# Mixtures of experts summed in PSUM in a fused eight-step network, with weighed activations and a projection by tiles

## The chip, the core and the metric

The kernel runs on one core of one Trainium2 chip. A core has a matrix engine (TensorE, PE in the rows), VectorE (DVE), ScalarE (ACT), GpSimd (POOL) and a SyncE queue (SP) that issues the transfers. Engines run side by side and wait for each other by semaphores. Matrix products land in PSUM, eight banks P[0] to P[7] of 128 partitions by 512 float32 columns. The metric is the device time of one execution in microseconds; lower is better.

## The reference

Tokens are 8 batches of 56 rows of 256 numbers. Four layers each add a gated attention over a context of 1500 rows and a gated mixture of experts:

```python
x = x + tanh(g_xattn[l]) * attention_l(layernorm(x), ctx, ...)
x = x + tanh(g_ffn[l])   * mixture_l(layernorm(x), ...)

# layer 0: 16 experts of width 176, best 6 of the softmax; a shared expert of width 352
combine = softmax(logits) kept for the best 6
moe_out = sum_e combine[:, e] * ((silu(x @ w1g[e]) * (x @ w1u[e])) @ w2[e])
# layer 1: 16 experts of width 128, best 4, weights made to sum to 1
out = shared / 5 + moe_out * 4 / 5
# layer 2: 8 experts, best 2 made to sum to 1, no shared expert
# layer 3: 8 experts, best 2; the input is scaled: silu(p*(x@g)) * (p*(x@u)), plus a shared expert
```

The attention of layer 1 looks at a window of 9 context rows; its result goes through one projection.

## The kernel before

The work is eight steps in a row: attention 0, mixture 0, the window attention of layer 1, mixture 1, attention 2, mixture 2, attention 3, mixture 3. The order on each engine is written out by hand.

**A mixture** works in units: 27 chunks of 128 hidden columns in layer 0 (CHUNKS, cut by chunk_units so that two of three hold parts of two experts' halves), and 20, 8 and 9 units of width 128 in layers 1 to 3. For one unit TensorE does an *up* (twelve products of 448 columns, 448 being 8 times 56 tokens: gate and up halves, two halves of the input, three passes each, since each operand is split into a leading part and a rest). ScalarE applies silu (L1392 in layer 0, L1436 after), VectorE multiplies by the up half (L1966, L2036), ScalarE rounds the leading part into act_b (L1406, L1442) and VectorE takes the rest (L1968, L2039). Then TensorE does a *down*: the tokens' activations are the stationary operand, in four tiles of 128 tokens, and the down weights wds move, 256 columns a product (L612; L943 in layer 0). VectorE multiplies each token's row by its expert's weight from cw and adds it into acc, which lies in onat (L1989, L2046, four instructions a unit; L1989 runs twelve times for three chunks). At the end residual (L1676) adds the gated sum to x.

TensorE's order is up(u+1), down(u). act_b, sg and wds have two buffers, wus and the ring of layer 0 hold four units. ScalarE makes the leading part of the weights (L1368, L1382, L1373, L1399), GpSimd the rest (L285, L300, L291, L306); SP loads raw weights into wu and wd, four deep.

**Routing** is done by VectorE: scores, the best K, their weights (routing_scores, routing_weights, L1882 to L1935). In layer 3 the probabilities go through DRAM to be spread over all partitions into pb, and scale (L2027) multiplies the gate half before silu.

**Loads for the window step** (14 transfers, some 5 MB) are issued by SP in mixture 0 in one piece (L559), between the seventh and the eighth unit of weights. In mixtures 1 and 2 SP loads four units of both kinds of weights, and then the next attention's first context (1.5 MB), which ScalarE rounds before its first silu (first_context, L1201; then weights_lead).

**The window step** ends in a loop over eight batches b. At b = 6 and 7 there is no more key work for later batches. After the loop TensorE does the out projection, 32 products of 256 columns (L1099, shown as 64 records), then add_banks (L1666) adds both banks to x and the layer norm begins (L1639 to L1646). After mixture 0 TensorE first does absorbed_weights (L974, L978).

## Time and profile before

| | us |
|---|---|
| median of 3 runs | 1774.03 |
| lowest and highest | 1770.74, 1780.41 |
| profiled execution, its own time | 1766.92 |
| its span | 1765.1 |
| mixture 0, first up to first product of absorbed_weights | 403.1 to 557.5 |
| out projection of the window step and its add | 701.3 to 718.3 |
| mixture 1, from its layer norm to its residual's end | 718.3 to 822.5 |
| mixture 2, the same | 1198.4 to 1259.1 |
| mixture 3, the same | 1695.2 to 1760.1 |

The profile is one execution. Busy shares over the whole span mix eight steps; TensorE is busy 89% of it. What a change in one step is worth is read from that step: which engine is idle there, how long, and what ended the idle time. A timeline row gives the start, the length from first start to last end, the engine, the line, the tiles and the count, and in brackets the idle time before it and what ended it.

### The profile page before, as it was taken

To read this page: it belongs to the slowest core of one execution; us is meant where nothing else is said; L and a number is where in the kernel's file an instruction comes from. 1 tells how busy PE (TensorE), PEld (TensorE's weight loads), DVE (VectorE), ACT (ScalarE), POOL (GpSimd) and SP (SyncE) were. 2 spreads that over 40 slices of the span, in tenths; PEclk is the share of its full clock that TensorE was granted. 3 is DMA by queue.
4 is the path that set the end of the run, shared out by engine and by line. 5 is a ranking of instruction groups with operands and counts; after the bars stand their busy time and mean duration, and the time that the engine had idled before them with its cause. 6 is when DMAs were issued, how large, how long until landed. Compare 5 with 4: busy or idle time off the path is not lost. (4 is left out here: it accounts for less than half of the span.)

```text
span 1765.1 us, 37287 instructions
## 1 busy us (share of the span) xinstructions
PE 1578.9 (89%) x14564; PEld 1308.8 (74%) x14564; DVE 1156.0 (65%) x2771; ACT 946.8 (54%) x1560; POOL 504.0 (29%) x498
## 2 busy tenths in 40 slices
PE   5999999976997898698899999966889999999966
PEld 3788888865776556697688888865768888888865
DVE  6787777744555753488677767755666676666746
ACT  3566666644442544354467666643336667655642
POOL 2222222105443840253222222202542333331013
PEclk9999999987998999899999999986999999999978
DMA  4111111009220030233111111002101111100022
GB/s 152 40 41 41 41 41 41 2 2 244 76 75 4 19 89 1 101 99 93 52 52 52 52 52 52 2 25 98 45 36 36 37 36 36 36 2 2 2 61 73
DMA packets 48389, 89.91 MB, mean 51 GB/s; under 512 B 16000, under 2 KB 36528, under 8 KB 44888
## 3 DMA queue, kind: packets, MB, share of 16 engines
q1 hardware_dynamic: 46024, 80.81, 14.4%
q0 software_dynamic: 2192, 6.72, 1.4%
q8 instruction: 117, 1.92, 0.4%
q14 instruction: 56, 0.46, 0.1%
HBM read 87.04 MB, written 0.48 MB: 50 GB/s over the span
## 5 line engine op out<-in xcount | busy, mean ns | idle before, releaser
L252 POOL TENSOR_TENSOR C<-area,C 128x750 fp32r<-128x750 f32 x96 | 171.6, 1807 | 365.7 <-ACT C L1201 365.7
L1257 ACT ACTIVATE area<-P 125x448 f32<-125x448 f32 x384 | 203.6, 541 | 99.2 <-PE P L700 97.5
L612 PE MATMUL P<-C,ws 128*128 128x500 f32 x864 | 217.3, 401 | 16.8 <-POOL C L252 12.7
L612 PEld LDWEIGHTS P<-C,ws 128*128 128x128 f32 x864 | 159.6, 191 | 53.4 <-issue 20.2
L1762 DVE COPY area<-P 125x448 f32<-125x448 f32 x192 | 119.6, 623 | 103.3 <-PE P L700 102.8
L612 PE MATMUL P<-ws,C 128*125 128x256 f32 x1152 | 145.9, 284 | 3.1 <-DVE flags L1617 1.8
L612 PEld LDWEIGHTS P<-ws,C 128*125 128x125 f32 x1152 | 138.3, 186 | 12.0 <-issue 7.5
L718 PE MATMUL P<-area,v 125*32 125x112 f32 x4608 | 143.7, 265 | 2.5 <-ACT hT L1268 2.5
L679 PE MATMUL P<-K,Qm 32*112 32x500 f32 x1728 | 137.6, 415 | 7.5 <-DVE v L1711 4.1
L718 PEld LDWEIGHTS P<-area,v 125*32 125x32 f32 x4608 | 107.4, 111 | 43.0 <-issue 16.9
L612 PE MATMUL P<-hs,wus_a 128*128 128x448 f32 x444 | 118.7, 387 | 12.5 <-POOL wus_b L300 9.7
L1711 DVE COPY v<-P 125x512 f32<-125x512 f32 x144 | 94.0, 687 | 46.9 <-PE P L718 25.0
L278 POOL TENSOR_TENSOR SUP<-h,SUP 128x500 fp32r<-128x500 f32 x48 | 59.7, 1261 | 192.6 <-DVE h L1702 192.6
L1248 ACT ACTIVATE Sk<-Sk,nm 112x1500 f32<-112x1500 f32 x64 | 98.6, 1541 | 29.5 <-DVE nm L1731 29.5
L1248 ACT ACTIVATE area<-area,nm 112x1500 f32<-112x1500 f32 x64 | 98.6, 1541 | 19.5 <-DVE nm L1731 19.5
L700 PE MATMUL P<-ident,area 112*125 112x112 f32 x768 | 102.3, 286 | 4.0 <-ACT area L1248 2.0
L700 PE MATMUL P<-ident,Sk 112*125 112x112 f32 x768 | 101.4, 284 | 4.4 <-ACT Sk L1248 2.0
L700 PEld LDWEIGHTS P<-ident,area 112*125 112x125 f32 x768 | 93.4, 194 | 15.5 <-issue 10.2
L700 PEld LDWEIGHTS P<-ident,Sk 112*125 112x125 f32 x768 | 92.8, 193 | 15.9 <-issue 10.5
L612 PEld LDWEIGHTS P<-hs,wus_a 128*128 128x128 f32 x444 | 86.6, 201 | 21.0 <-POOL wus_b L300 10.1
L1201 ACT ACTIVATE C<-area 128x750 fp32r<-128x750 f32 x96 | 74.1, 820 | 50.4 <-PE P L612 37.8
L679 PEld LDWEIGHTS P<-K,Qm 32*112 32x112 f32 x1728 | 66.9, 170 | 40.7 <-issue 22.4
(298 smaller groups left out, 3170.9 us busy)
## 6 DMA issues: line engine op xcount, KB each, us to landing
area<-in_ctxT SPq DMA_DIRECT2D x24, 1500.0 KB, 6.5
wu<-in_up SPq DMA_DIRECT2D x37, 256.0 KB, 2.6
wu<-in_up SPq DMA_DIRECT2D x36, 192.0 KB, 2.9
maskf<-in_mask SPq DMA_DIRECT2D x16, 328.1 KB
wd<-in_down SPq DMA_DIRECT2D x37, 128.0 KB, 2.6
win<-in_wo SPq DMA_DIRECT2D x1, 2048.0 KB, 12.4
pb<-prT SPq DMA_DIRECT2D x8, 224.0 KB, 3.5
wd<-in_down SPq DMA_DIRECT2D x18, 96.0 KB, 2.2
```

Of the source, the lines that this page charges most:

```text
L252: nc.gpsimd.tensor_tensor(C[:, 1, o, c0:c0 + NCTX // 2], ctxT[:, o, c0:c0 + NCTX // 2], C[:, 0, o, c0:c0 + NCTX // 2].bitcast(F32), ALU.su ...
L278: nc.gpsimd.tensor_tensor(SUP[:, 1, o, CH * c:CH * c + CH], sup_f[:, g % 2, :], SUP[:, 0, o, CH * c:CH * c + CH].bitcast(F32), ALU.subtrac ...
L612: ins = nc.tensor.matmul(out, w(wi, k), x(xi, k), start=first and j == 0, stop=last and j == 2)
L679: last = nc.tensor.matmul(P[j][0:PR, 0:CH], Qm[r, qi, o, :], K[r, ki, o, CH * c:CH * c + CH], start=i == 0, stop=i == 2)
L700: last = nc.tensor.transpose(P[TURN[g]][0:CT, PR * j:PR * j + PR], S[n % RINGS][0:PR, c0:c0 + CT], ident[0:PR, 0:PR])
L718: last = nc.tensor.matmul(P[5][r:r + 32, c0:c0 + PR], v[0:CT, j, 32 * p:32 * p + 32], PT[0:CT, p % 2, j // 4, PR * (j % 4):PR * (j % 4) + PR],
L1201: nc.scalar.activation(C[:, 0, o, c0:c0 + NCTX // 2], ctxT[:, o, c0:c0 + NCTX // 2], ACT.Copy).then_inc(sem("ctx_hi"), 1)
L1248: nc.scalar.activation(S[n % RINGS][0:PR, :], S[n % RINGS][0:PR, :], ACT.Exp, bias=nm[0:PR, p:p + 1], accum_out=rsum[0:PR, B % 2, p:p + 1] ...
L1257: nc.scalar.activation(PT[0:CT, p % 2, g, 0:4 * PR], P[TURN[g]][0:CT, 0:4 * PR], ACT.Copy).then_inc(sem("pt_act"), 1)
L1711: V.tensor_copy(v[0:CT, 2 * j:2 * j + 2, :].rearrange("p j d -> p (j d)"), P[bank][0:CT, :]).then_inc(sem("v_ready"), 1)
L1762: V.tensor_copy(PT[0:CT, p % 2, 1, 0:4 * PR], P[TURN[1]][0:CT, 0:4 * PR]).then_inc(sem("pt_dve"), 1)
```

## The change

1. **All mixtures in one form.** first_mixture and mixture become one function. The down turns round: the weights wds are the stationary operand (two tiles of 128 columns) and the 448 tokens move, six products of 448 columns a unit. They add up in P[4] and P[5] over all units of a mixture; acc, cw and the adds of VectorE (L1979 to L1991, L2046) are gone.
2. **Weighing.** The weight of an expert is multiplied into the activations before they are split. The probabilities are turned into rows pT by four transposes, split by VectorE in two instructions, and for each weighed unit one product with a stationary pick (a column of pick64, or pair_pick where a chunk holds two experts) spreads one row over 128 partitions in P[6] or P[7]. VectorE multiplies sg by it, one instruction more a unit. The shared units of layer 1 are multiplied by 1/5. In layer 3 ScalarE copies the spread row to pb, and VectorE uses it twice; the way through DRAM is gone.
3. **LAG = 2.** TensorE's order is up(c), the product that spreads the row of c, down(c-2). Before unit `first` (3, 4, 0, 1 in layers 0 to 3; in layer 2 after up(1)) TensorE does the transposes and waits for pT. VectorE does the scores before unit 2 and the weights before unit 3 (layers 0 and 1), before unit 0 (layer 2) or 1 (layer 3). The logits of layer 0 come before the first up, no longer after the second.
4. **End.** ScalarE and VectorE copy P[4] and P[5] to yT, TensorE turns it back by eight transposes into P[6] and P[7], two gated adds go to x. The next step's first work on TensorE no longer waits for acc.
5. **Loads.** In mixture 0 the transfers for the window step (the largest cut in four: 17) are issued one after each chunk from chunk 1 on. In the other mixtures three units' ups, one down, one up, one down are loaded, then the context, then the rest; ups are split three units ahead.
6. **Out projection by tiles** (project): token tile 0 in batch 6, tile 1 in batch 7, each in two halves, tiles 2 and 3 at the end; half of the add and half of the layer norm's statistics come early.

```diff
-                    for t in range(TT):
-                        last = three_passes(P[4 + 2 * k + t // 2][:, D * (t % 2):D * (t % 2) + D],
-                                            lambda ai, t: act_b[0:I, k, ai, 128 * t:128 * t + 128],
-                                            lambda wi, t: wds[0:I, k, wi, :], t, True, True)
-                    last.then_inc(sem("down_done"), 1)
...
+                    nc.tensor.matmul(P[6 + j % 2][:, 0:NB * NQ], pick, pT[:, :], start=True, stop=True).then_inc(sem("pb_psum"), 1)
...
+                    for o in range(KT):
+                        last = three_passes(P[4 + o][:, 0:NB * NQ], lambda wi, o: wds[:, k, wi, 128 * o:128 * o + 128],
+                                            lambda ai, o: act_b[:, k, ai, 0:NB * NQ], o, c == 0, c == N - 1)
+                    last.then_inc(sem("down_done"), 1)
...
+                for c in range(N + LAG):
+                    if c < N:
+                        up(c)
+                    for r in (0, 1) if c == 1 else (c,) if 2 <= c < N else ():
+                        if r == first:
+                            probabilities_to_rows()
+                        if r >= first:
+                            probabilities(r)
+                    if c >= LAG:
+                        down(c - LAG)
+                pe.wait_ge(sem("y_act"), l + 1)
+                pe.wait_ge(sem("y_dve"), l + 1)
+                for t in range(TT):
+                    for o in range(KT):
+                        last = nc.tensor.transpose(P[6 + t // 2][:, D * (t % 2) + 128 * o:D * (t % 2) + 128 * o + 128],
+                                                   yT[:, o, 128 * t:128 * t + 128], ident[:, :])
...
+                    if c >= WEIGHED_FROM[l]:
+                        dve.wait_ge(sem("gu_taken"), n0 + c + 1)
+                        if c < first:
+                            last = V.tensor_scalar(sg[:, k, :], sg[:, k, :], 1.0 / (K + 1.0), None, ALU.mult)
+                        elif l == 3:
+                            last = V.tensor_tensor(sg[:, k, :], sg[:, k, :], pb[:, k, :], ALU.mult)
                         else:
-                            last = V.tensor_tensor(dst, dst, P[4 + j][:, :], ALU.add)
-                    last.then_inc(sem("acc_done0"), 1)
...
+                            dve.wait_ge(sem("pb_psum"), PB_BASE[l] + c - first + 1)
+                            last = V.tensor_tensor(sg[:, k, :], sg[:, k, :], P[6 + (c - first) % 2][:, 0:NB * NQ], ALU.mult)
...
+                for c in range(N):
+                    if c == min(first, 2):
+                        routing_scores(l)
+                    if c == min(first, 3):
+                        routing_weights(l)
+                    if c == first:
+                        probability_rows()
+                    activate(c)
...
+                        if 1 <= c < 18:
+                            next_layer(c - 1)
...
+                    if b >= NB - 2:
+                        project(b - (NB - 2), range(4))
                     turn_weights(b)
                     if b + 2 < NB:
                         terms(b + 2)
+                    if b >= NB - 2:
+                        project(b - (NB - 2), range(4, NP))
                     sums(b)
...
-                        last = nc.tensor.matmul(P[t // 2][:, D * (t % 2):D * (t % 2) + D], ocT[:, hp, 128 * t:128 * t + 128],
-                                                wuvo[:, hp, :], start=hp == 0, stop=hp == NP - 1)
-                last.then_inc(sem("out1_psum"), 1)
+                for t in range(2, TT):
+                    project(t, range(NP))
```

How the change moves instructions, at three places. VectorE in mixture 0, around chunks 3 to 6. Before (L1966 and L1968 belong to a chunk, L1981 and L1989 add into acc):

```order
L1966 TENSOR_TENSOR sg<-sg,P 128x448
L1968 TENSOR_TENSOR act_b<-sg,act_b 128x8x56
L1981 TENSOR_TENSOR onat<-onat,P 128x512 x2
L1966 TENSOR_TENSOR sg<-sg,P 128x448
L1968 TENSOR_TENSOR act_b<-sg,act_b 128x8x56
L1966 TENSOR_TENSOR sg<-sg,P 128x448
L1968 TENSOR_TENSOR act_b<-sg,act_b 128x8x56
L1989 SCALAR_TENSOR_TENSOR onat<-P,cw,onat 128x256 x8
```

Now, from the end of the routing on (L1928 and L1929 split the rows pT, L1952 weighs):

```order
L1889 TENSOR_TENSOR lg<-lg 128x64
L1928 CAST pT<-P 16x448
L1929 TENSOR_TENSOR pT<-P,pT 16x448
L1943 TENSOR_TENSOR sg<-sg,P 128x448
L1952 TENSOR_TENSOR sg<-sg,P 128x448
L1955 TENSOR_TENSOR act_b<-sg,act_b 128x448
L1943 TENSOR_TENSOR sg<-sg,P 128x448
```

The adds are gone, each unit has three instructions, and the rows pT stand ahead of unit 3.

SP in mixture 0, after the first seven units of up weights (wu) and four chunks of down weights (wd). Before:

```order
L510 DMA wu<-in_up 128x2x192 x3
L559 DMA win<-in_wuqT 128x1536
L559 DMA win<-in_wukT 128x1024
L559 DMA win<-in_wuvT 128x1024
L559 DMA win<-in_wqr 96x1024
L559 DMA win<-in_wdq 128x192
```

Now:

```order
L527 DMA wu<-in_up 128x2x192 x5
L534 DMA wd<-in_down 64x256 x2
L527 DMA wu<-in_up 128x2x192
L534 DMA wd<-in_down 32x256
L534 DMA wd<-in_down 96x256
L566 DMA win<-in_wuqT 128x1536
```

Weights of later chunks now stand between the window step's transfers.

TensorE at the end of the window step, from batch 6's turn of the weights (L1061; now L1040) to the projection. Before (L1071 are the sums of a batch; now L1050):

```order
L1052 MATMUL P<-win,area 128x72 x7
L1061 MATMUL P<-ident,v 72x128 x7
L1071 MATMUL P<-qT,win 128x128 x7
L1061 MATMUL P<-ident,v 72x128 x7
L1071 MATMUL P<-qT,win 128x128 x7
L1099 MATMUL P<-win 128x256 x32
```

Now:

```order
L1031 MATMUL P<-win,area 128x72 x7
L1059 MATMUL P<-win 128x256 x4
L1040 MATMUL P<-ident,v 72x128 x7
L1059 MATMUL P<-win 128x256 x4
L1050 MATMUL P<-qT,win 128x128 x7
L1059 MATMUL P<-win 128x256 x4
L1040 MATMUL P<-ident,v 72x128 x7
L1059 MATMUL P<-win 128x256 x4
L1050 MATMUL P<-qT,win 128x128 x7
L1059 MATMUL P<-win 128x256 x16
```

Sixteen of the 32 products stand ahead of the last sums.

## Rows read from the trace of the kernel before

**Rows 1.** Windows: stretch, length, busy time (count) of PE, PEld, DVE, ACT, POOL, clock share, DMA.

```profile
403.00:557.50 154.50, 127.76 (x760) 107.81 (x760) 80.13 (x180) 59.22 (x120) 66.57 (x70) 0.93 0.39 105
727.00:821.00 94.00, 83.86 (x489) 78.40 (x489) 69.13 (x148) 45.84 (x88) 47.84 (x44) 0.94 0.29 94
1208.00:1258.00 50.00, 37.94 (x196) 34.94 (x196) 33.19 (x76) 22.96 (x41) 25.13 (x21) 0.85 0.19 62
1706.00:1759.00 53.00, 39.22 (x220) 34.41 (x220) 35.58 (x81) 17.65 (x36) 17.99 (x16) 0.92 0.29 73
```

**Rows 2.** Timeline of TensorE in mixture 0: downs of the start of two periods of three chunks.

```profile
454.52 4.47 PE L943 MATMUL P<-wds,act_b 128*128 128x256 f32 x36 [0.52 <-DVE act_b L1968]
...
469.59 4.47 PE L943 MATMUL P<-wds,act_b 128*128 128x256 f32 x36 [0.52 <-DVE act_b L1968]
```

**Rows 3.** Timeline in mixture 0: one of SP's transfers for the window step, TensorE's longest stop.

```profile
412.73 8.56 SPq L559 DMA_DIRECT2D tmp<-in_cosq  x1
...
434.96 1.11 PE L612 MATMUL P<-hs,wus_a 128*128 128x448 f32 x2 [9.68 <-POOL wus_b L300]
```

**Rows 4.** Timeline of TensorE in mixture 1's steady part: up, down, up.

```profile
773.39 2.60 PE L612 MATMUL P<-hs,wus_a 128*128 128x448 f32 x12
775.83 1.59 PE L612 MATMUL P<-wds,act_b 128*128 128x256 f32 x12
777.26 2.60 PE L612 MATMUL P<-hs,wus_b 128*128 128x448 f32 x12
```

**Rows 5.** Timeline, ends and starts of steps: transposes, logits, first ups, absorbed_weights.

```profile
557.53 5.35 PE L974 MATMUL P<-win 128*96 128x64 f32 x32 [1.80 <-issue]
...
721.29 1.94 PE L599 MATMUL P<-ident,h 128*128 128x128 f32 x8 [4.46 <-DVE h L1646]
725.30 3.60 PE L859 MATMUL P<-gw,hT 128*128 128x16 f32 x16 [2.07 <-ACT hT L1192]
...
728.73 6.47 PE L612 MATMUL P<-hs,wus_a 128*128 128x448 f32 x24
740.53 2.90 PE L612 MATMUL P<-wds,act_b 128*128 128x256 f32 x12 [5.33 <-DVE act_b L2039]
```

**Rows 6.** Timeline of VectorE: first and last of the routing weights in mixtures 0 and 1.

```profile
420.94 0.39 DVE L1903 MAX8 top<-lg 128x8 f32<-128x16 f32 x4
...
423.80 0.23 DVE L1925 TENSOR_TENSOR lg<-lg 128x64 f32<-128x64 f32 x1
...
739.77 0.39 DVE L1903 MAX8 top<-lg 128x8 f32<-128x16 f32 x4
...
745.69 0.20 DVE L1931 TENSOR_SCALAR lg<-lg 128x64 f32<-128x64 f32 x1
```

**Rows 7.** Timeline of ScalarE at the start of mixture 1: the next context, first silu.

```profile
730.06 2.98 ACT L1201 ACTIVATE C<-area 128x750 fp32r<-128x750 f32 x4 [4.38 <-DMA area<-in_ctxT]
...
736.96 0.54 ACT L1436 ACTIVATE sg<-P 128x448 f32<-128x448 f32 x1
```

**Rows 8.** Timeline at the end of the window step: last sums, out projection, add.

```profile
697.01 2.97 PE L1071 MATMUL P<-qT,win 72*128 72x128 f32 x14 [1.06 <-ACT qT L1496]
...
705.66 11.17 PE L1099 MATMUL P<-win 128*128 128x256 f32 x51
...
716.87 1.41 DVE L1666 SCALAR_TENSOR_TENSOR x<-P,tg,x 128x512 f32<-128x512 f32 x2 [21.93 <-PE P L1099]
```

**Rows 9.** Timeline of VectorE in mixture 3: one unit and the start of the next.

```profile
1720.97 0.61 DVE L2027 TENSOR_TENSOR sg<-P,pb 128x448 f32<-128x448 f32 x1
1722.28 0.62 DVE L2036 TENSOR_TENSOR sg<-sg,P 128x448 f32<-128x448 f32 x1 [0.70 <-ACT sg L1436]
1723.61 1.02 DVE L2039 TENSOR_TENSOR act_b<-sg,act_b 128x448 fp32r<-128x448 f32 x1 [0.71 <-ACT act_b L1442]
1724.55 1.65 DVE L2046 SCALAR_TENSOR_TENSOR onat<-P,cw,onat 128x256 f32<-128x256 f32 x4
1726.12 0.61 DVE L2027 TENSOR_TENSOR sg<-P,pb 128x448 f32<-128x448 f32 x1
```

More of the change, by code:

```diff
@@ L907, in up, with logits @@
+                def logits():
+                    for t in range(TT):
+                        for k in range(KT):
+                            last = nc.tensor.matmul(P[4][:, 16 * t:16 * t + E], hT[:, k, 128 * t:128 * t + 128],
+                                                    gw[:, l, k, 0:E], start=k == 0, stop=k == 1)
+                    last.then_inc(sem("logits"), 1)
                 def up(c):
@@ L921, in logits, with probabilities_to_rows @@
-                def logits():
+                        last.then_inc(sem("gu_done"), 1)
+                def probabilities_to_rows():
+                    pe.wait_ge(sem("cw_ready"), l + 1)
                     for t in range(TT):
-                        for k in range(KT):
-                            last = nc.tensor.matmul(P[7][:, 16 * t:16 * t + 16], hT[:, k, 128 * t:128 * t + 128],
-                                                    gw[:, 0, k, 0:16], start=k == 0, stop=k == 1)
-                    last.then_inc(sem("logits"), 1)
@@ new lines, in lead @@
+                        act.wait_ge(sem("down_done"), n0 + c - 1)
+                    if c >= WEIGHED_FROM[l]:
+                        act.wait_ge(sem("weighed"), weighed(l, c))
+                    else:
+                        act.wait_ge(sem("gu_taken"), n0 + c + 1)
+                    nc.scalar.activation(act_b[:, k, 0, 0:NB * NQ], sg[:, k, :], ACT.Copy).then_inc(sem("act_hi"), 1)
+                for c in range(N):
+                    if c == min(first, 2):
+                        routing()
+                    if l == 3 and c >= first:
+                        spread_out(c)
+                    silu(c)
+                    if l == 0:
+                        for v in units_ahead(c):
+                            up_lead0(v)
+                    elif c + 3 < N:
+                        up_lead(l, (c + 3) % 4, c + 3)
+                    down_lead(c)
+                    lead(c)
@@ L1945, in mixture_clears @@
-                for k in range(2):
-                    for e in range(2):
-                        last = V.memset(act_b[:, k, e, :].rearrange("p (b q) -> p b q", q=QP)[:, :, NQ:QP].bitcast(F32), 0.0)
-                step(last)
+                for o in range(KT):
+                    V.memset(yT[:, o, :].rearrange("p (b q) -> p b q", q=QP)[:, :, NQ:QP], 0.0)
+                if l == 0:
+                    step(V.tensor_tensor(pick64[:, :], ident[0:64, 0:16], ident[0:64, 32:48], ALU.add))
+                    V.tensor_copy(pair_pick[:, :].rearrange("p (e n) -> p e n", e=16),
+                                  pick64[:, :].bitcast(F32).rearrange("p (e o) -> p e o", o=1).broadcast_to([64, 16, 64]))
@@ L2178, in _ @@
                 l = s // 2
-                layer_norm(s not in (0, 4))
+                layer_norm(s not in (0, 4), range(2, TT) if s == 3 else range(TT))
                 if s == 0:
```

494 lines of the change are left out of this document (178 added, 316 removed).

## Prediction, made before the changed kernel was run

> **What bounds the kernel now.** I read the busy time by stretches first [rows 1]. In the four mixtures TensorE is the busiest engine by far, and still idles 26.7 of 154.5 us in mixture 0, 10.1 of 94 in mixture 1, 12.1 of 50 in mixture 2 and 13.8 of 53 in mixture 3. VectorE is next with 52 to 74%. So a mixture is TensorE's work plus its waits. Then I read timelines for what ends the waits. In the steady part of mixture 0 three chunks take 469.59 - 454.52 = 15.07 us, and 36 of their 48 down products stand in one block of 4.47 us, 124 ns each [rows 2]. One stop of 9.68 us is not of the steady part [rows 3]: GpSimd had no weights to split, because SP was held 8.56 us at one transfer in its block of transfers for the window step, with the next weights behind it. In the steady part of mixture 1 a unit takes 3.87 us, 2.44 for the up (203 ns a product) and 1.43 for the down (119 ns), with no wait at all [rows 4]. What mixture 1 loses, it loses at its start: ScalarE gets the next context late, and its first silu comes at 736.96, 5 us after the first up is done [rows 5, 7].
>
> **Units.** The new down is six products of 448 columns. Its nearest row is the up, 203 ns a product [rows 4], so 1.22 us; the spreading product is taken at the same 0.20. Bounds for it: 0.12 (the 256-column product) and 0.37 (a 448-column product at the low clock; see below). A weighed unit costs 2.44 + 1.22 + 0.20 = 3.86 us. Mixture 1's steady part is therefore worth nothing (3.87 to 3.86), whatever VectorE saves: its four adds of 1.65 us a unit [rows 9] lay beside TensorE's work. Mixture 0 goes from 5.02 a chunk to 3.86, since the products over 64 and 128 rows (16 a chunk) and the waits for acc fall away.
>
> What must hide under 3.86: VectorE multiplies 0.62, weighs 0.62, waits for ScalarE's leading part 0.71 and takes the rest in 0.6 to 1.0, 2.7 to 3.0 us. A down is two units behind, so its activations have some 6 us after their up; with the cover gone (that is, with the lag at one) about 1 us a unit would show. GpSimd's 66.6 us for the whole of mixture 0 [rows 1] are 2.5 a chunk, under 3.86. I take all that as hidden.
>
> **Mixture 0.** Before, 403.1 to 557.5 [rows 1, 5]. After: the first up is 2.3 us later. The logits now come first and take 3.60 at the low clock [rows 5], of which 2.0 lie in the wait for hs that was idle before: 1.6. VectorE now builds pair_pick ahead of hT, some 1.6 us more (1024 columns, where 448 take 0.61), of which 0.9 were idle: 0.7. Then 27 ups (65.9), 27 downs (33.0) and 24 spreads (4.9), 103.8 us. The first ups run slowly: 24 took 6.47 instead of 4.88, 1.6 more [rows 5].
>
> The new wait: after up(3) TensorE waits for the routing, with down(1) and every later up behind it. By VectorE's order unit 2 is done about 0.8 us after up(3) ends, the weights take 3.1 [rows 6], then four transposes (1.0, half of the eight of [rows 5]), then two instructions of VectorE on pT (1.25) and the handovers: TensorE stands 6.4 us. A further 1.8 goes to the low clock after it. Bounds: 4 and 10 (the weights took 6.1 in mixture 1 [rows 6], beside GpSimd's work). The end: the last down waits 0.7 for its activations, the copies take 0.6, eight transposes 2.0, 3.4 with handovers, after which absorbed_weights can start. Sum: 403.1 + 2.3 + 103.8 + 1.6 + 6.4 + 1.8 + 3.4 = 522.4, with 0.4 for small waits 522.8. **Gain 34.7 us.** 9.7 of it is the stop of [rows 3]; the transfers now stand one by one between weights that are prefetched about three chunks (11 us) ahead, and their issue (about 0.6 each) plus that of the weights stays under 3.86 a chunk. They keep their 5 MB, so the transfer rate rises from 105 GB/s to about 150.
>
> **Window step.** A warm record of the out projection takes 216 ns (51 of them to the end at 716.83 [rows 8]), a token tile of 16 records 3.45. Tiles 0 and 1, four halves of 1.73, go between the turns and sums of batches 6 and 7 and fill three waits like the 1.06 before the last sums (3.0 in all): the last sums start at 697.0 + 6.9 - 3.0 = 700.9. They shrink from 2.97 to 1.75 with the clock up; tiles 2 and 3 take 6.9 more, to 709.6, and the last store of the sums (1.2) hides under tile 2. The add after that is 0.7 instead of 1.41. End 710.3 instead of 718.28 [rows 8]. **Gain 8.0 us**; bounds 6 and 9.
>
> **Mixture 1.** Its start is bound by transfers that begin when x is done, so the 0.7 of early statistics does not count. The context arrives 0.8 us earlier (256 KB less ahead of it), so the first silu ends near 735. Then scores before unit 2, weights before unit 3, in VectorE's order: unit 2 is done at 745.6, the weights at 750.4 (4.8 us, between 4 and 6.1), unit 3 at 752.9, pT at 754.2. TensorE has done up 0 to 4 and down 0, 1 at 747 and stands 7 us less its transposes. From 754.3: 15 ups, 18 downs, 16 spreads, 61.9, low clock 1.8, end 4.1: 822.1 against 822.5. **Gain 0.4**, bounds -3 and +4. Here the old waits (5.33 before the first down [rows 5]) turn into the new one.
>
> **Mixture 2.** No shared unit, so everything waits for the routing. The first up starts at 1208.3 [rows 1]; ScalarE is free of the context 8 us later, as in mixture 1 [rows 5, 7], so the exponentials end at 1216.2; the weights take 5.5 to 6 beside GpSimd's work [rows 6], to 1222.4; transposes and pT, to 1224.8; up(2) from 1225.6 at the low clock, down(0), and from up(3) at 1230.9 on five ups, seven downs and five spreads, 21.7, and 3.5 of end. The next attention can start at 1256.1 instead of 1257.9. **Gain 1.8**, bounds -2 and +5.
>
> **Mixture 3.** The round trip through DRAM goes; the routing waits behind up(1). VectorE's period was 1726.12 - 1720.97 = 5.15 [rows 9]; without the adds (1.65) and with one more multiplication (0.62) it is 4.12, so here VectorE is the bound, not TensorE's 3.86. First weighed unit done at 1722.7, seven more by 1751.5, down, copy, four to eight transposes, add: 1756.7 instead of 1760.1. **Gain 3.4**, bounds 0 and 7.
>
> In [rows 9] the multiplication by P (one operand in SBUF) stays at 0.62 while the rest, with both operands in SBUF, takes 1.02 beside GpSimd's work. The Trainium skill (SBUF — State Buffer, Who interferes with whom) says that an instruction of VectorE with two inputs in SBUF blocks against GpSimd's reads, and one with a single such input doesn't. The trace agrees. By that rule the second multiplication of layer 3 alone, by pb from SBUF, could take 1.02: 4.5 a unit, and a gain of 0.4 instead of 3.4.
>
> **Sum.** 34.7 + 8.0 + 0.4 + 1.8 + 3.4 = 48.3 us against the profiled execution's 1766.9 (span 1765.1 and 1.8 around it): 1718.6. That execution was 7.1 under the median of the runs shown, so on the median's scale 1774.0 - 48.3 = **1726 us**.
>
> **Rivals.**
> - *Supply.* Mixture 0's weights come through transfer, ScalarE, GpSimd in one order, and three links may not keep 3.86: up to 786 KB of the window's data now stand ahead of a unit's weights, and two gathers of GpSimd lie between the splits. For it: the stop of [rows 3] was of this kind. Against it: GpSimd needs 2.5 of 3.86, four units are in flight. If chunks took 4.5: 24 x 0.64 = 15 less, 1741. It would show as waits of TensorE for wus_b.
> - *Longer routing.* The four routing waits are the least certain term, and a wait of TensorE costs its clock as well. Three more us in each: 1738. Against it: only in mixtures 1 and 2 does GpSimd work at that time.
> - *Faster products.* The Trainium skill (TensorE: Matmul & The Clock Gate, Back-to-back issue gap) gives a warm gap of N/2.4 + 2.5 ns, 189 ns for 448 columns and 109 for 256, where the rows have 203 and 119 to 124. A down of 448 columns that reached it, as a mechanism of this kernel the six products running closer than the ups do in the row, would give 6 x 64 x 0.014 = 5 us more: 1721. Against it: twelve ups in a row, back to back, stay at 203 [rows 4].
> - *The clock stays low (slower than before).* After each stop the rows show 24 products at 270 ns on average instead of 203 [rows 5]; at the low level, 1.2 GHz, 448 columns are 0.37. If the waits in each unit kept TensorE there through mixture 0, 19 products x 0.17 = 3.1 a chunk, 85 us, end at 1811. It decides once more than 16 of the 27 chunks run low. Against it: the share is 0.93 in mixture 0 with more waits than will be left.
>
> **Chances.** Forecast as it stands 0.74, with a range of its own of 1716 to 1737; supply 0.11; longer routing 0.08; faster products 0.04; low clock 0.02; anything else 0.01. A measurement of this kernel can tell about 0.5% (9 us) from no change. All but the last cases are faster by more: faster 0.96, same 0.02, slower 0.02. The range, 1714 to 1742, takes in the supply case and the routing's bounds.
>
> **What would show it.** Right: mixture 0 near 120 us with 3.86 a chunk and one stop of about 6 us before the first pT; no stop for wus_b; mixture 1 unchanged in length, with a stop of 6 to 7 us between up(4) and down(2); 4.1 us a unit in mixture 3, paced by VectorE; the window's add near 8 us earlier. Wrong: a period over 4 in mixture 0, TensorE waiting for act_b in the steady part, or a projection that pushes batch 7's sums out.

## The result, and the profile after

The changed kernel takes 1747.15 us (median of 4 runs, 1742.06 to 1751.14) where the kernel before takes 1774.17 (4 runs, 1770.74 to 1780.41). The ratio is 0.9842, with a 95% interval of 0.9804 to 0.9881. It is faster by 27 us, 1.6%. The prediction was 48 us faster, 1726, with a range up to 1742, so the direction was right and the size was outside the range.

The profiled execution took 1751.14 us (span 1749.3). The four mixtures first, in the view of busy time by stretches (columns as in [rows 1]). Each stretch begins among or just behind a mixture's logits and first ups (in mixture 2 behind its first two ups, so its row is not to be set against the one of [rows 1]) and ends about when its last transposes are done (mixture 3: begin):

```profile
400.30:531.70 131.40, 123.25 (x539) 101.50 (x540) 61.76 (x107) 58.94 (x120) 62.25 (x68) 0.94 0.44 123
696.80:801.10 104.30, 93.76 (x398) 77.33 (x399) 51.27 (x90) 47.13 (x89) 48.15 (x43) 0.91 0.26 77
1200.00:1242.80 42.80, 33.12 (x139) 26.17 (x140) 24.12 (x51) 16.90 (x34) 25.16 (x20) 0.88 0.09 23
1686.00:1741.00 55.00, 46.76 (x183) 37.41 (x182) 30.10 (x56) 22.90 (x45) 16.00 (x15) 0.84 0.10 33
```

VectorE has lost what was meant to go: in mixture 1 it was 69.13 of 94 us busy and is 51.27 of 104. But TensorE is *more* busy there, 93.76 us against 83.86, with 398 records against 489. In mixture 0 it idles 8.2 us instead of 26.7, so waits can't be what is missing there. They are seen in the view of TensorE's waits in mixture 0 (403 to 530), which is complete here:

```profile
PE P L896 <- DVE lg L1889: 5.0, 1, 5.0
PE P L913 <- DVE pT L1929: 1.4, 1, 1.4
PE P L620 <- DVE act_b L1955: 0.7, 1, 0.7
PE P L620 <- DVE lg L1852: 0.3, 1, 0.3
```

No wait for weights: the stop of 9.68 us [rows 3] is gone. And yet a chunk does not take the 3.86 us forecast. This is TensorE's timeline in the steady part of mixture 0, where [rows 2] stood: the spread product (L913), the six products of the down (L620, act_b), the first products of the next up, and the next spread:

```profile
443.90 0.47 PE L913 MATMUL P<-pT,pair_pick 64*128 64x448 f32 x1
444.30 1.48 PE L620 MATMUL P<-act_b,wds 128*128 128x448 f32 x6
445.62 0.57 PE L620 MATMUL P<-hs,wus_a 128*128 128x448 f32 x2
...
448.15 0.46 PE L913 MATMUL P<-pT,pick 64*128 64x448 f32 x1
```

From spread to spread it takes 448.15 - 443.90 = 4.25 us, with no bracket on any row, those left out included (a bracket stands for a stop of over 0.15 us), so no engine is waited for. The spread begins, and the down begins 0.40 us later instead of 0.20; the down's six products take 1.32 instead of 1.22, with the 0.1 between the first and the second; the up and what follows it take 2.53 instead of 2.44, with the 0.1 ahead of the next spread. The same 4.25 stands in mixtures 1 and 2 (751.58 to 755.84 in the place of [rows 4]).

For the rest I cut each trace at the same instruction, the one that starts each layer norm on VectorE (sm<-mv, 128x4; eight in a run). Step lengths in us, from two profiles of each kernel (the second ones are experiments, below):

| step | before | before, again | changed | changed, again | forecast gain |
|---|---|---|---|---|---|
| mixture 0 | 163.44 | 165.05 | 140.36 | 141.18 | 34.7 |
| window step | 159.53 | 167.74 | 154.80 | 159.52 | 8.0 |
| mixture 1 | 104.26 | 104.75 | 114.72 | 113.98 | 0.4 |
| mixture 2 | 60.74 | 60.63 | 61.79 | 61.63 | 1.8 |
| mixture 3 | 68.09 | 67.31 | 69.55 | 69.71 | 3.4 |
| attentions 0, 2, 3 together | 1197.0 | 1198.6 | 1196.1 | 1194.2 | 0 |

A single attention differs by up to 3.6 us between two profiles of one kernel (attention 2 of the changed one: 379.9 and 376.4).

Mixture 0 gained 23.5 us (means), 11 short. Mixture 1 *lost* 9.9, mixture 2 lost 1.0, mixture 3 lost 1.9. So besides the spread there is something at mixture 1's and mixture 3's own places. In mixture 1 it is at the start. TensorE, and then VectorE, there:

```profile
713.18 2.58 PE L620 MATMUL P<-act_b,wds 128*128 128x448 f32 x6 [4.56 <-DVE lg L1852]
```

```profile
705.83 1.37 DVE L1947 TENSOR_SCALAR sg<-sg 128x448 f32<-128x448 f32 x1
...
711.00 1.64 DVE L1955 TENSOR_TENSOR act_b<-sg,act_b 128x448 fp32r<-128x448 f32 x1 [0.64 <-ACT act_b L1412]
...
712.81 0.22 DVE L1852 TENSOR_TENSOR lg<-P,sm 128x64 f32<-128x64 f32 x1
...
725.26 0.39 DVE L1947 TENSOR_SCALAR sg<-sg 128x448 f32<-128x448 f32 x1
```

The first down (713.18) stands for 4.56 us until VectorE has read the logits out of bank P[4], which the down will overwrite. VectorE comes to that late, since the constant factor of the shared expert's units (L1947) takes 1.37 us in the first unit, while GpSimd works, and 0.39 in the fourth, when GpSimd stands idle. The second unit's L1955, with both operands in SBUF, takes 1.64. In mixture 3 it is VectorE's second weighing (L1949), where [rows 9] stood:

```profile
1710.95 0.62 DVE L1940 TENSOR_TENSOR sg<-P,pb 128x448 f32<-128x448 f32 x1
...
1713.00 1.61 DVE L1949 TENSOR_TENSOR sg<-sg,pb 128x448 f32<-128x448 f32 x1
1715.31 0.62 DVE L1955 TENSOR_TENSOR act_b<-sg,act_b 128x448 fp32r<-128x448 f32 x1 [0.70 <-ACT act_b L1412]
1715.86 0.62 DVE L1940 TENSOR_TENSOR sg<-P,pb 128x448 f32<-128x448 f32 x1
```

1715.86 - 1710.95 = 4.91 us a unit against the forecast 4.12, and 1.61 for an instruction priced at 0.62. The last three units, whose L1949 meets only the end of one short GpSimd instruction and takes 0.83 to 0.85, are done 4.12 to 4.14 apart.

The end of the window step did what was forecast. Timeline of TensorE and VectorE from the product that spreads the last batch's mask row on; [rows 8] answer to it:

```profile
666.79 0.49 PE L1029 MATMUL P<-mrow,pick 8*128 8x504 f32 x1 [0.78 <-ACT win L1457]
...
680.44 7.07 PE L1059 MATMUL P<-win 128*128 128x256 f32 x32
```

```profile
687.55 0.75 DVE L1635 SCALAR_TENSOR_TENSOR x<-P,tg,x 128x512 f32<-128x512 f32 x1 [6.93 <-PE P L1059]
```

From 666.79 to the end of the add at 688.30 it takes 21.5 us (21.5 or 23.2 in the other profiles that have this part). Before, it was 30.0 (688.27 to 718.28), and 32.7 in the second profile.

### The profile page after: what moved, and what is told of

It reads as the page before. It is cut to its first block and busy times, and to the rows that moved or that the text cites. A ratio compares the mean times of both kernels' runs of the same rounds, so it can differ in the third digit from the quotient of the medians.

```text
span 1749.3 us, 36355 instructions
## 1 busy us (share of the span) xinstructions
PE 1590.5 (91%) x14184; PEld 1298.5 (74%) x14184; DVE 1109.2 (63%) x2577; ACT 957.7 (55%) x1574; POOL 506.2 (29%) x498
## 5 line engine op out<-in xcount | busy, mean ns | idle before, releaser
L620 PE MATMUL P<-C,ws 128*128 128x500 f32 x864 | 216.9, 400 | 13.2 <-POOL C L268 12.6
L620 PEld LDWEIGHTS P<-C,ws 128*128 128x128 f32 x864 | 159.0, 191 | 49.3 <-issue 20.1
L620 PE MATMUL P<-ws,C 128*125 128x256 f32 x1152 | 145.9, 284 | 3.0 <-DVE flags L1586 1.8
L620 PEld LDWEIGHTS P<-ws,C 128*125 128x125 f32 x1152 | 138.3, 186 | 11.7 <-issue 7.5
L620 PE MATMUL P<-hs,wus_a 128*128 128x448 f32 x444 | 119.5, 390 | 0.0
L620 PE MATMUL P<-act_b,wds 128*128 128x448 f32 x384 | 98.9, 396 | 11.0 <-DVE act_b L1955 6.2
L1955 DVE TENSOR_TENSOR act_b<-sg,act_b 128x448 fp32r<-128x448 f32 x64 | 50.6, 791 | 84.8 <-ACT act_b L1412 84.8
```

What stands on the lines that cost most here:

```text
L620: ins = nc.tensor.matmul(out, w(wi, k), x(xi, k), start=first and j == 0, stop=last and j == 2)
L1955: V.tensor_tensor(act_b[:, k, 1, 0:NB * NQ], sg[:, k, :], act_b[:, k, 0, 0:NB * NQ].bitcast(F32), ALU.subtract).then_inc(sem("act_ready"), 1)
```

## The experiments

Experiments 1 to 4 edit the changed kernel; 5 to 10 also have the 128-row spread of experiment 2. Experiment 1 also runs the kernel before once more. "r" is the ratio to the kernel before, with its interval. The median of the kernel before is 1773.5 beside experiments 1 to 4, 1770.7 beside 5 to 8 and 1774.7 beside 9 and 10, so across these groups r and the lengths of the steps say more than a difference of medians.

### 1. The changed kernel and the kernel before, once more

> The changed kernel once more, unchanged. It says how far one profile of it stands for it: the first profile (1751.1 us) lay 4 us above the median of its runs, had a weighed unit of 4.25 us in mixtures 0 and 1, one VectorE instruction of 3.95 us beside GpSimd at 575.8 and TensorE at half its clock from 576 to 589 in the window step. Theory: the unit of 4.25 us comes back in every mixture; the slow stretch of the window step is a coincidence of two engines that may be gone, and then the span is 4 to 7 us shorter. If the slow stretch is there again at the same place, it belongs to the change.

Measured: median 1747.64 us, r 0.9867 (0.9816 to 0.9918). The unit is 4.25 us again. The slow VectorE instruction in the window step is gone from its place, so it was a coincidence. But TensorE's clock fell at that place all the same, and the window step was 4.7 us *longer* than in the first profile. The expectation that the span would be shorter did not hold: 1752.2.

> The kernel before once more, unchanged, for a second profile. The two profiles of the changed kernel are 14.4 us and 12.9 us shorter in span than the first of before (1765.1), while the medians differ by 27. Theory: the first profile of before was a short one (7 us under its median), by the clock and by which engine got there first in steps that the change doesn't touch; a second one has a span nearer 1772, the steps of the four mixtures within 0.5 us of the first profile, and the difference in the attentions and the window step. Rival: the mixtures themselves vary by some us, and then differences of steps taken from single profiles are worth no more than that.

Measured: 1777.75 us (one run), span 1775.9. The theory held in the main: of the 10.8 us between the two profiles of before, 8.2 are in the window step. But the mixtures differ by 0.1, 0.5, 0.8 and 1.6 us, where it said up to 0.5. So a difference of over 2 us in a mixture can be read from single profiles, one of 5 us in the window step can't. It also explains why the two first profiles differ by only 15.8 us where the medians differ by 27.

Two things vary in the window step. One is an instruction with two lengths. VectorE's row and GpSimd's rows beside it, in the changed kernel's first profile and then in its second:

```profile
575.80 3.95 DVE L2019 SCALAR_TENSOR_TENSOR win<-onat,mkv,win 64x504 f32<-64x504 f32 x1
```

```profile
574.65 3.08 POOL L383 TENSOR_TENSOR area<-area,h 64x512 f32<-64x512 f32 x2
577.63 1.59 POOL L383 TENSOR_TENSOR area<-area,oT 64x512 f32<-64x512 f32 x1
```

```profile
578.39 0.95 DVE L2019 SCALAR_TENSOR_TENSOR win<-onat,mkv,win 64x504 f32<-64x504 f32 x1
```

```profile
577.23 3.53 POOL L383 TENSOR_TENSOR area<-area,h 64x512 f32<-64x512 f32 x2
```

In the first case VectorE's instruction ends at 579.75, 0.5 us after the third of GpSimd's additions, when GpSimd has run out of work and waits for VectorE. In the second it takes 0.95 between two additions, and GpSimd's pair is 0.45 longer than the 3.08. It took 0.97 in the first profile of before and 3.94 in the second; over all fourteen profiles of this document it took 0.95 to 0.97 in five and 3.94 to 3.96 in nine. Behind the 3.95 TensorE stood 2.45 us.

The other is the clock. It did not fall because of that instruction: the products of the changed kernel's first profile are slow from 575.96 on, before the stop of 2.45 us, and in its second profile, with the short instruction, they are slow from 578.57 on. Both times TensorE had just stood for 1.7 to 1.8 us for VectorE's oT. The granted clock went to 0.50, the lower of its two levels (1.2 GHz). View of busy time by stretches in the first profile (PE busy, clock, DMA):

```profile
574.00:579.00 5.00, 2.25 (x6) 0.69 0.00 0
579.00:584.00 5.00, 4.10 (x12) 0.50 0.00 0
```

What sets the two profiles apart is a second fall, behind a stop of 2.4 us for GpSimd in both: it is soon over in the first profile and fills the whole stretch in the second.

```profile
596.00:616.00 20.00, 18.56 (x103) 0.91 0.41 108
```

```profile
596.00:616.00 20.00, 20.00 (x67) 0.50 0.27 78
```

Over the whole window step the granted clock is 0.95 and 0.88 in the two profiles of before (159.5 and 167.7 us), 0.93 and 0.89 in those of the changed kernel (154.8 and 159.5 us): the longer step is the one with the lower clock.

### 2. The spread product with 128 rows

```diff
-        pick64 = sb("pick64", [64, 16], F32R)
+        pick64 = sb("pick64", [128, 16], F32R)
...
-                        pick = pick64[:, e:e + 1].broadcast_to([64, 128])
+                        pick = pick64[:, e:e + 1].broadcast_to([128, 128])
```

pair_pick and pT get 128 rows likewise, and the rows from 64 on are zero.

> The product that spreads a probability over the partitions contracts 128 rows (64 of them zeros) and not 64, so that its weight load and its product have the shape in rows of those before and behind it. Theory A: the 0.40 us per weighed unit that the prediction missed are the price of changing between 128 and 64 rows, in the weight load that can't run ahead. Then the unit goes from 4.25 to 3.9 us, and the kernel gains 48 units x 0.35 = about 17 us against the changed kernel (1730). Theory B: they are the price of any single product with its own weights and its waits between two long groups. Then the unit stays at 4.25 and the time within 3 us of 1747.

Measured: 1731.63 us, r 0.9773 (0.9718 to 0.9828), 16.0 us less than the changed kernel beside it; the ranges of the runs don't touch (1725.02 to 1733.36 and 1745.54 to 1754.03). TensorE in mixture 0:

```profile
444.76 0.36 PE L913 MATMUL P<-pT,pair_pick 128*128 128x448 f32 x1
444.96 1.38 PE L620 MATMUL P<-act_b,wds 128*128 128x448 f32 x6
446.18 0.57 PE L620 MATMUL P<-hs,wus_a 128*128 128x448 f32 x2
...
448.62 0.37 PE L913 MATMUL P<-pT,pick 128*128 128x448 f32 x1
```

448.62 - 444.76 = 3.86 us, to the hundredth what was forecast for the unit. All three intervals that were too long are now 0.20, 1.22 and 2.44. The steps shorten by 10.2, 5.0 and 2.8 us (mixtures 0 to 2, against the mean of the two profiles), 18.1 together, where 24 + 16 + 8 = 48 spreads times 0.39 are 18.7. Theory A held and B fell: it is not the isolated product or its waits, since nothing of these changed.

The rows of the weight loads (PEld) show where the time goes, as theory A had it. The last product of the up ahead of the spread begins at 447.86 in the changed kernel, and at 448.42 with 128 rows. The loads of the spread's weights and of the next down's, in the changed kernel:

```profile
448.15 0.18 PEld L913 LDWEIGHTS P<-pT,pick 64*128 64x128 f32 x1 [0.31 <-issue]
448.55 0.91 PEld L620 LDWEIGHTS P<-act_b,wds 128*128 128x128 f32 x5 [0.21 <-issue]
```

And with 128 rows:

```profile
448.42 0.19 PEld L913 LDWEIGHTS P<-pT,pick 128*128 128x128 f32 x1
448.63 1.00 PEld L620 LDWEIGHTS P<-act_b,wds 128*128 128x128 f32 x5
```

With 128 rows each load begins together with the product ahead of its own. With 64 rows the spread's load begins only at 448.15, with its own product, and the down's first load at 448.55, with its own product; both stand idle before it for nothing that the profile names.

The trace of the kernel before held the same price. [rows 2] merges products of two kinds in its 36, as the view by shapes of 454.5 to 458.9 says:

```profile
L943 PE MATMUL P<-wds,act_b 128*128 128x256 f32 x12 | 2.5, 316 | 0.5 <-DVE act_b L1968 0.5
L943 PE MATMUL P<-wds,act_b 64*128 64x256 f32 x24 | 2.5, 312 | 0.0
```

The 64-row ones begin in pairs, both of the first pair at 455.07:

```profile
455.07 0.39 PE L943 MATMUL P<-wds,act_b 64*128 64x256 f32 x2
```

So the block has 12 + 12 = 24 places, visits 64 rows four times (three pairs each time), and takes 458.92 - 454.52 = 4.40 us to the next up. At the 0.119 of [rows 4] the places are worth 2.86; the other 1.54 are 0.38 for each visit.

### 3. Without the spread products

> Leaves part of the computation out: only the first two spread products of each mixture are issued, and the later units are weighed by what these left in PSUM; everything else runs as in the changed kernel. It prices the product by its absence. Forecast of the record (0.20 us a unit): the unit goes from 4.25 to 4.05 us and 42 units of mixtures 0 to 2 give 8 us. Theories A and B alike (0.60 us a unit): the unit goes to 3.66 us and they give 25 us (1722). If the unit stays above 3.9 us, the miss is not in the product, but in the order of up and down itself, or in another engine.

The edit: `if j >= 2: return` ahead of the product, so that only the first two of each mixture are issued, and the waits for it bounded. Measured: 1719.64 us, r 0.9703 (0.9651 to 0.9755). Down to down is now 446.13 - 442.50 = 3.63 and, over three units of mixture 1, 3.65:

```profile
747.03 1.38 PE L620 MATMUL P<-act_b,wds 128*128 128x448 f32 x6
748.25 2.60 PE L620 MATMUL P<-hs,wus_a 128*128 128x448 f32 x12
750.68 1.38 PE L620 MATMUL P<-act_b,wds 128*128 128x448 f32 x6
```

So a 64-row spread costs 4.25 - 3.65 = 0.60 us a unit and a 128-row one 3.86 - 3.65 = 0.21.

### 4. The spread product twice

> Each spread product is issued twice in a row, with the same operands and result. Theory A and B (the cost is in changing to it and back): the second one costs no more than a product of this width, 0.20 us, the unit goes to 4.45 us and the kernel to 1747 + 48 x 0.2 = 1757. Theory C (each such product costs 0.4 to 0.6 by itself): the unit goes to 4.65 to 4.85 us and the kernel to 1766 to 1776.

The edit: `for again in range(2)` around the product. Measured: 1753.90 us, r 0.9892 (0.9862 to 0.9923), 6.3 more than the changed kernel, where theories A and B said 1757 and C at least 1766. Spread pair to spread pair, 449.40 - 444.97 = 4.43 us:

```profile
444.97 0.66 PE L914 MATMUL P<-pT,pair_pick 64*128 64x448 f32 x2
...
449.40 0.67 PE L914 MATMUL P<-pT,pick 64*128 64x448 f32 x2
```

The second 64-row product costs 0.18, no more than one of 128 rows. The 0.4 belong to the change of row count, once per visit, for one product or two. Theory C fell.

### 5. Routing scores early

```diff
-                    if c == min(first, 2):
+                    if c == 0:
                         routing_scores(l)
```

> The kernel with 128 spread rows (rows128, 1731.6 us), and the routing scores and their exponential ahead of the first activation of every mixture instead of behind the second. In mixture 1 TensorE waited 3.8 to 4.6 us ahead of the first down until VectorE had read the logits out of the bank that the down overwrites, while VectorE had stood idle for 8.9 us before its first activation. Theory: that wait goes, the step that holds mixture 1 (109.3 us) shortens by 3 to 5 us, the others stay, total 1727. Rival: the first down then waits for its activations instead, which come no earlier, and the step shortens by under 1 us.

The same on ScalarE for the exponential. Measured: 1724.57 us, r 0.9726 (0.9675 to 0.9778); mixture 1 107.30 instead of 109.33 (109.00 and 108.70 in the profiles of experiments 7 and 9, which leave it as it was). The wait of 3.8 us for the bank is gone, but TensorE waits 2.16 us at up(2) and 4.01 instead of 1.64 for the routing weights. The gain is 1.4 to 2.0, between theory and rival: about half of the wait moved.

### 6. The constant factor inside the multiplication

```diff
+                    if WEIGHED_FROM[l] <= c < first:
+                        V.scalar_tensor_tensor(sg[:, k, :], P[2 + k][:, 0:NB * NQ], 1.0 / (K + 1.0), sg[:, k, :], ALU.mult, ALU.mult
+                                               ).then_inc(sem("gu_taken"), 1)
```

> The kernel with 128 spread rows, and the constant factor of the shared expert's units in mixture 1 folded into the VectorE multiplication that reads the up product from PSUM, so that the separate tensor_scalar on SBUF data goes (three of four took 1.3 to 1.4 us beside GpSimd instead of 0.39; a memset of one element takes its place to signal). Theory: VectorE is on the path at the start of mixture 1, and the step of 109.3 us shortens by 2.5 to 4 us (two of the instructions lie ahead of the read that the first down waits for). Rival: they are covered by TensorE's own cold products, under 1 us.

Measured: 1723.70 us, r 0.9733 (0.9696 to 0.9769); mixture 1 104.44, 4.9 us less than in experiment 2 and 4.3 to 4.6 less than in experiments 7 and 9. TensorE's first down:

```profile
704.93 1.46 PE L620 MATMUL P<-act_b,wds 128*128 128x448 f32 x6 [1.66 <-DVE lg L1852]
706.22 2.61 PE L620 MATMUL P<-hs,wus_b 128*128 128x448 f32 x12
```

The wait is 1.66 instead of 3.80, and the up behind it takes 2.61 instead of 4.01, for TensorE kept its clock. This is a little over the theory (2.5 to 4). The wait alone is 2.1 of it, and a part goes back to the routing weights, which TensorE now waits 2.97 us for instead of 1.64.

### 7. Layer 3 weighed from PSUM

```diff
-                        elif l == 3:
-                            last = V.tensor_tensor(sg[:, k, :], sg[:, k, :], pb[:, k, :], ALU.mult)
```

> The kernel with 128 spread rows, and the second weighing of layer 3 reads the spread probability from PSUM and not from its SBUF copy (the copy stays for the first weighing; the spread of unit c now waits until unit c-2 is weighed). Theory: the 1.61 us of this multiplication are its two SBUF inputs beside GpSimd; from PSUM it takes 0.62, the five units of 4.90 us go to 3.9 and the three of 4.13 to 3.9, so mixture 3 goes from 69.9 to 64 to 65 us, total 1726. Rival: GpSimd slows the instruction whatever it reads, or ScalarE is next behind it: 0 to 1 us.

With this branch gone, layer 3 takes the product with P[6] or P[7] as the others do. Measured: 1724.90 us, r 0.9754 (0.9711 to 0.9797); mixture 3 65.46 instead of 69.89. VectorE:

```profile
1683.48 0.62 DVE L1949 TENSOR_TENSOR sg<-sg,P 128x448 f32<-128x448 f32 x1
1684.81 1.00 DVE L1952 TENSOR_TENSOR act_b<-sg,act_b 128x448 fp32r<-128x448 f32 x1 [0.70 <-ACT act_b L1410]
...
1687.77 0.62 DVE L1949 TENSOR_TENSOR sg<-sg,P 128x448 f32<-128x448 f32 x1
```

The weighing takes 0.62 as forecast. The last instruction of the unit, which has two operands in SBUF and took 0.62 when it came behind the long one, now takes 1.00. The unit is 4.29 us on VectorE, not 3.9: part of the block passed on to the next instruction of that kind. The rival (slow whatever it reads) fell.

### 8. Downs one unit behind

```diff
-LAG = 2
+LAG = 1
```

> The kernel with 128 spread rows, and the downs one unit behind the ups instead of two (undoes that part of the change). Worked out from its rows: activations are ready about 3.2 us behind the end of their up when nothing holds ScalarE's copy, and the down would want them 0.2 + 1.2 + 2.4 + 0.2 = 4.0 us behind it. Theory: one unit would do, the unit stays at 3.86 us in mixtures 0 to 2, the total within 4 us of 1731.6. Rival: the second unit of distance is what hides the routing and GpSimd's disturbances: the unit goes to 4.1 to 4.3 us or the starts lengthen, total 1740 to 1752.

Measured: 1739.17 us, r 0.9821 (0.9783 to 0.9858), 7.5 more than experiment 2 has with the lag at two. Half of each theory: the unit stays at 3.86 (442.49 to 446.35 in mixture 0, 753.17 to 757.04 in mixture 1), so in the steady part the second unit of distance is worth nothing. But the starts are longer (and one late unit in each of mixtures 1 and 2 takes 4.4), and with them the mixtures, by 2.0, 2.9, 3.4 and 1.6 us (0 to 3). In mixture 1:

```profile
708.65 2.58 PE L620 MATMUL P<-act_b,wds 128*128 128x448 f32 x6 [7.94 <-DVE lg L1852]
```

With two ups to do before the first down instead of three, TensorE stands 7.94 us instead of 3.80.

### 9. The out projection in one piece

```diff
-                    if b >= NB - 2:
-                        project(b - (NB - 2), range(4))
```

> The kernel with 128 spread rows, and the out projection of the window step issued whole behind the last batch, as before the change (undoes that part). From the traces: from the last product that spreads a batch's mask row to the start of mixture 1 it took 30.0 us before and 21.5 after. Theory: this part alone is these 8.5 us; the same stretch goes back to 29 to 30 us and the total from 1731.6 to about 1740. Rival: the gain of the stretch came from something else (tiles of normalisation, a clock); then it stays under 24 us.

(The second call goes too, and all four tiles come behind the loop.) Measured: 1736.05 us, r 0.9794 (0.9752 to 0.9837), 4.4 more. The stretch, which starts at 660.55, ends at 689.05:

```profile
672.41 15.85 PE L1059 MATMUL P<-win 128*128 128x256 f32 x64
```

```profile
688.30 0.75 DVE L1631 SCALAR_TENSOR_TENSOR x<-P,tg,x 128x512 f32<-128x512 f32 x1 [5.37 <-PE P L1059]
```

28.5 us, so this part is 7.0 of the 8.5. The other 1.5 are not told apart by a run; the add in two pieces, which was left in, ends after 0.75 us instead of 1.41.

### 10. The improvements together

> 128 spread rows, early routing scores, the shared factor folded in and layer 3 weighed from PSUM, together. The steps of the single runs: mixture 1 shortened by 2.0 and 4.9 us, mixture 3 by 4.5. Theory: the gains of mixture 1 overlap (both took from the wait for the logits' bank, 3.8 us, of which the factor alone left 1.7), so mixture 1 comes to 103 to 105 us, mixture 3 to 65 us, total about 1722. Rival: they add up: mixture 1 at 102.4, total 1720; if the early scores only hand the wait to the routing weights, 1724.

Measured: 1723.78 us, r 0.9715 (0.9682 to 0.9747); mixture 1 104.38, mixture 3 65.41. The gains of mixture 1 overlap entirely: early scores add nothing to the folded factor.

> As the three together, and the routing weights one or two units earlier on VectorE (ahead of unit 1), with the probabilities turned and copied one unit earlier in mixtures 0 and 1. Rows of rows128: TensorE waits 4.99 us for the routing weights of mixture 0 and 1.35 for the copied probabilities; 1.64 and 2.85 in mixture 1 (2.97 and 2.55 with the factor folded in). Theory: VectorE's idle time ahead of its first activations holds the routing, and mixture 0 shortens by 3 to 5 us and mixture 1 by 2 to 4 against the three together, total about 1715. Rival: the routing stands then ahead of activation 1, the up of unit 3 waits for it, TensorE stops at an earlier place for as long and its clock falls there: within 2 us of the three, or slower.

```diff
-                    if c == min(first, 3):
+                    if c == min(first, 1):
                         routing_weights(l)
```

Measured: 1718.96 us, r 0.9681 (0.9646 to 0.9716), the fastest: about 56 us below the kernel before, 28 below the changed one. The expectation of about 1715 was 4 us too low. Mixture 0 126.92 against 130.17, within the theory. TensorE's stops in mixture 0:

```profile
417.34 0.61 PE L896 MATMUL P<-ident,lg 128*16 128x128 f32 x4 [1.36 <-DVE lg L1887]
420.30 2.00 PE L620 MATMUL P<-act_b,wds 128*128 128x448 f32 x6 [2.36 <-DVE pT L1928]
```

3.7 us instead of the 5.8 of the three together (4.42 and 1.35). Mixture 1 gained only 0.6 instead of 2 to 4: the rival holds there, with a new stop of 4.30 us of an up for activations that queue behind the routing.

## Why the prediction was right or wrong

**The step that failed** is "the spreading product is taken at the same 0.20", with its bounds of 0.12 and 0.37. It costs 0.60, outside its own bounds. Both came from rows of products with 128 rows between others with 128 rows; the price is not in the product, but in the change of row count before and behind it, 0.1 + 0.2 + 0.1 us. A bound made of other products could not hold it. The pattern was in the trace of before, inside [rows 2]: I divided its 4.47 us by 36 and took 124 ns for the price of a product, but 24 of the 36 run in pairs over 64 rows, and the block holds four changes of row count at 0.38 us each (experiment 2). The reading did no harm to the old 5.02 us a chunk, which was measured whole; it hid the term that failed. 48 units times 0.39 are 18.7 us, 16.0 by the medians, of the 21 that were missing. In the profiles more is missing, 31 us between the forecast gains and the measured ones of the table: 18.1 for the spreads, 4.3 to 4.9 for the constant factor in mixture 1, 4.4 for the weighing in mixture 3. The Trainium skill has the rule (TensorEngine Tiling (Array Packing), Tiling Modes, Key Properties): changing the tiling mode drains the engine. It gives no time. The runs agree if products over 64 rows count as another mode than those over 128: the cost comes once per visit (experiment 4) and goes with the rows (experiment 2). This was the rule that spoke against the change, and I did not weigh it.

**Mixture 0.** Forecast 34.7, measured 23.5; with 128 rows 33.7 (164.25 to 130.54). The rest of that term nearly held: the unit of 3.86, no stop for weights. From up(3) to pT the forecast had 6.4 us, with the transposes in it; measured were 5.01 + 1.02 + 1.35, 7.4. The transfers moved 123 GB/s, not 150.

**Window step.** Forecast 8.0 for its end, measured 8.5. Not forecast: absorbed_weights, at full clock now (granted 1.00 from 524 to 536, 0.60 from 548 to 562 before) that TensorE hardly waits ahead of it, took 6.4 us instead of 9.6 (531.68 to 538.07, and 557.53 [rows 5] to 567.16); part of that is chance, since the first of its two groups of products took 5.35 in the first profile of before and 3.57 in the second, against 2.85. The step as a whole gained 6.5 (means), but its own variation is as large.

**Mixture 1.** Forecast a gain of 0.4, measured a loss of 9.9. The spread is 5.0 to 5.6 of it (experiments 2, 7 and 9) and the constant factor 4.3 to 4.9 (experiment 6): with both out it takes 104.44, the length of before. The term had counted two multiplications of 0.62 for every unit, but the shared units' is another instruction, a tensor_scalar on SBUF data. The Trainium skill's rule (SBUF — State Buffer, Who interferes with whom) was quoted incompletely in the prediction: it names two kinds of VectorE instruction that block against GpSimd, those with two inputs in SBUF and those in a mode that uses both ports, which tensor_scalar can be. The trace agrees with the half I left out: 1.37 us beside GpSimd and 0.39 alone.

**Mixture 2.** Forecast a gain of 1.8, measured a loss of 1.0; with 128 rows it takes 58.88, a gain of 1.8 against 60.7.

**Mixture 3.** Forecast a gain of 3.4, measured a loss of 1.9. Here the case of the prediction's paragraph on the Trainium skill's rule decided it: the weighing by pb was slow, and worse than the 1.02 taken for it (1.61). From PSUM the step gains 2.2 (65.46 against 67.7). The prediction named this and gave it no chance of its own; it should have been a rival.

**The lag.** That "with the cover gone (that is, with the lag at one) about 1 us a unit would show" was wrong. Nothing shows per unit in the steady part; 7.5 us show in the total, most of them at the starts.

**Rivals.** Supply: no wait for weights in mixture 0. Longer routing: 1.0 longer in mixture 0, where the rival had 3; in mixture 1 it was 1.24 + 2.85 with 4.56 before it. Faster products: the down's six take 1.22 between 128-row products, 203 ns each, as the ups. Low clock: 0.94 in mixture 0. None of the rivals was what happened. With 128 rows the kernel stands at 1731.6, inside the forecast's own range of 1716 to 1737, but in part by luck: mixtures 1 and 3 are still 5 to 6 us short of their forecasts each, and the window step, which varies by itself, is 2.9 better than its.

**Left open.** Which of the two lengths the window step's VectorE instruction takes, and how long TensorE's clock stays low behind the stops, was seen in fourteen profiles and not steered. That the weight load of a product with another row count does not run ahead is seen (experiment 2); why it does not is not, nor what makes up the 0.1 us between the first product behind a change and the second. Only 64 rows against 128 were tried.

## What to carry to other kernels

Keep the row count of products equal in a stream: a 64-row product among 128-row ones costs 0.4 us more than itself here, and filling the operands up with zero rows brings it back to the 0.20 of its columns. Price a new instruction from a row of the same kind, operands and neighbours; where none exists, measure or widen. Ask for the shapes in a merged row before dividing its time by its count. On VectorE, an operand that already lies in PSUM is better read there than from a copy in SBUF while GpSimd works (0.62 against 1.61 us, of which 0.38 came back in the next instruction with two SBUF operands), and a constant factor belongs in an instruction that is there anyway.

## What the runs showed of the hardware that I had not expected

- A change from 128 to 64 rows and back costs TensorE 0.39 us in sum (4.25 against 3.86 us a unit), once per visit: a second 64-row product adds 0.18. In the rows the load of the weights does not run ahead of a change.
- VectorE's instruction with two SBUF operands took 0.95 to 0.97 or 3.94 to 3.96 us in the same place, beside a train of GpSimd additions: either it got in between two of them, or it ended only when the train did, three additions later. The Trainium skill says that whoever issues first blocks the other (SBUF — State Buffer, Who interferes with whom); that fits one addition, and the rows show a wait over three.
- Two profiles of one kernel differ by 8.2 us in one step of 160 us, by up to 3.6 in an attention, and by 1.6 at most in the mixtures.
